# A hypergraph node pass that adds x minus PSUM instead of gathered rows, and a PReLU that ScalarE starts from PSUM

### Which function is being tuned?

```python
def _prelu(x, a):
    return jnp.where(x >= 0, x, a * x)

def _hconv(x, W, b, src, dst, n):
    xt = x @ W
    m = jax.ops.segment_sum(xt[src], dst, num_segments=n) * Binv[:, None]
    out = jax.ops.segment_sum(m[dst], src, num_segments=n) * Dinv[:, None]
    return out + b

h = _prelu(_hconv(x, W1, b1, src, dst, n), a)
h = _hconv(h, W2, b2, src, dst, n) + x
L1 = _prelu(h, a)
x = _layernorm(x + L1)          # and a second layer norm's scaling of the same rows
```

### What does the change do?

In hyp2 DVE writes the scaled and shifted half chunks back into row_ps in PSUM; ScalarE (ACT) forms neg = relu(-row) from there, by halves; and DVE joins, one round later in its program and by halves, res = neg * (1-a) + row. neg has two buffers in place of one, and DVE's order becomes shift(c), sum(c+1), bend(c). In node1 add no longer reads g_in: it waits for TensorE's three pairs and forms x - (2x+g) = -y in three instructions of 128x512, and ACT's Relu drops the factor -1.

```diff
@@ -794,7 +794,8 @@
 
         meta, keep, rows = sb("meta", [P, META], I32), sb("keep", [P, CH], BF16), sb("rows", [P, TPC, C])
         acc, res = sb("acc", [P, H, CH]), sb("res", [P, TPC, C])
-        neg = ctx.enter_context(nc.sbuf_tensor(f"{name}_neg", [P, TPC, C], F32))
+        neg = [ctx.enter_context(nc.sbuf_tensor(f"{name}_neg{u}", [P, TPC, C], F32)) for u in range(WB)]
+        bend_by = ctx.enter_context(nc.sbuf_tensor(f"{name}_bend_by", [P, 1], F32))
         turn_ps = [ctx.enter_context(nc.psum_tensor(f"{name}_turn{u}", [P, H, CH], F32)) for u in range(WB)]
         row_ps = [ctx.enter_context(nc.psum_tensor(f"{name}_row{u}", [P, TPC, C], F32)) for u in range(WB)]
         loaded = [Tally(nc, f"{name}_loaded{u}", 32) for u in range(SL)]
@@ -803,8 +804,8 @@
         turned = Tally(nc, f"{name}_turned", H, lead=SL)
         summed = Tally(nc, f"{name}_summed", H, lead=SL)
         mapped = Tally(nc, f"{name}_mapped", 2, lead=SL)
-        affine = Tally(nc, f"{name}_affine")
-        bent = Tally(nc, f"{name}_bent")
+        affine = Tally(nc, f"{name}_affine", 2)
+        bent = Tally(nc, f"{name}_bent", 2)
         kept = Tally(nc, f"{name}_kept", 1, lead=SL)
         stored = [Tally(nc, f"{name}_stored{u}", 16) for u in range(SL)]
         zeroed = nc.alloc_semaphore(f"{name}_zeroed")
@@ -878,6 +879,8 @@
 
             @block.vector
             def _(dve):
+                if prelu:
+                    dve.tensor_scalar(bend_by[:], k.slope[:], -1.0, 1.0, ALU.mult, ALU.add)
                 dve.memset(acc[SL - 1][:], 0.0).then_inc(zeroed, 1)
                 summed.open(dve)
                 dve.wait_ge(zeroed, 1)
@@ -894,38 +897,63 @@
                                                acc[(u - 1) % SL][:, h, CH - 1:CH], ALU.mult, ALU.add
                                                ).then_inc(summed.sem, 1)
 
+                def shift_half(c, u, n):
+                    dve.wait_ge(mapped.sem, mapped.at(c, n + 1))
+                    for t in (2 * n, 2 * n + 1):
+                        factor = meta[u][:, INV + t:INV + t + 1].bitcast(F32) if scaled else 1.0
+                        to = row_ps[u % WB] if prelu else res[u]
+                        ins = dve.scalar_tensor_tensor(to[:, t, :], row_ps[u % WB][:, t, :], factor, bias[:],
+                                                       ALU.mult, ALU.add)
+                    return ins
+
                 def keep_chunk(c, u, turn):
                     if later(turn):
                         dve.wait_ge(stored[u].sem, stored[u].at(turn - 1))
-                    for t in range(TPC):
-                        if t % 2 == 0:
-                            dve.wait_ge(mapped.sem, mapped.at(c, t // 2 + 1))
-                        factor = meta[u][:, INV + t:INV + t + 1].bitcast(F32) if scaled else 1.0
-                        ins = dve.scalar_tensor_tensor(res[u][:, t, :], row_ps[u % WB][:, t, :], factor, bias[:],
-                                                       ALU.mult, ALU.add)
-                    if not prelu:
-                        ins.then_inc(kept.sem, 1)
-                        return
-                    ins.then_inc(affine.sem, 1)
-                    dve.wait_ge(affine.sem, affine.at(c))
-                    dve.wait_ge(kept.sem, kept.at(c - 1))
-                    dve.tensor_scalar(neg[:], res[u][:], 0.0, k.slope[:, 0:1], ALU.min, ALU.mult).then_inc(bent.sem, 1)
-                    dve.wait_ge(bent.sem, bent.at(c))
-                    dve.scalar_tensor_tensor(res[u][:], res[u][:], 0.0, neg[:], ALU.max, ALU.add).then_inc(kept.sem, 1)
+                    shift_half(c, u, 0)
+                    shift_half(c, u, 1).then_inc(kept.sem, 1)
+
+                def shift_chunk(c, u, turn):
+                    for n in range(2):
+                        shift_half(c, u, n).then_inc(affine.sem, 1)
+
+                def bend_chunk(c, u, turn):
+                    if later(turn):
+                        dve.wait_ge(stored[u].sem, stored[u].at(turn - 1))
+                    for n in range(2):
+                        at = slice(2 * n, 2 * n + 2)
+                        dve.wait_ge(bent.sem, bent.at(c, n + 1))
+                        ins = dve.scalar_tensor_tensor(res[u][:, at, :], neg[u % WB][:, at, :], bend_by[:, 0:1],
+                                                       row_ps[u % WB][:, at, :], ALU.mult, ALU.add)
+                    ins.then_inc(kept.sem, 1)
 
                 def step(c, u, turn):
+                    if prelu:
+                        shift_chunk(c, u, turn)
                     sum_chunk(c + 1, (u + 1) % SL, turn + (u + 1) // SL)
-                    if bias is not None:
+                    if prelu:
+                        bend_chunk(c, u, turn)
+                    elif bias is not None:
                         keep_chunk(c, u, turn)
                 sum_chunk(0, 0, 0)
                 rounds(dve, NCH - 1, SL, step, peel=1)
-                if bias is not None:
-                    keep_chunk(NCH - 1, (NCH - 1) % SL, (NCH - 1) // SL)
+                last_chunk = (NCH - 1, (NCH - 1) % SL, (NCH - 1) // SL)
+                if prelu:
+                    shift_chunk(*last_chunk)
+                    bend_chunk(*last_chunk)
+                elif bias is not None:
+                    keep_chunk(*last_chunk)
 
             @block.scalar
             def _(act):
                 if bias is None:
                     kept.open(act)
+
+                def lower_chunk(c, u):
+                    for n in range(2):
+                        at = slice(2 * n, 2 * n + 2)
+                        act.wait_ge(affine.sem, affine.at(c, n + 1))
+                        act.activation(neg[u % WB][:, at, :], row_ps[u % WB][:, at, :], ACT.Relu, scale=-1.0
+                                       ).then_inc(bent.sem, 1)
 
                 def weigh(c, u, turn):
                     act.wait_ge(gathered[u].sem, gathered[u].at(turn))
@@ -944,6 +972,8 @@
                             ins = act.activation(res[u][:, t, :], row_ps[u % WB][:, t, :], ACT.Copy,
                                                  scale=meta[u][:, INV + t:INV + t + 1].bitcast(F32) if scaled else 1.0)
                         ins.then_inc(kept.sem, 1)
+                    if prelu:
+                        lower_chunk(c, u)
                     act.wait_ge(kept.sem, kept.at(c))
                     act.dma_start(out[bass.ds(c * CH, CH), :].rearrange("(t p) f -> p t f", p=P), res[u][:]
                                   ).then_inc(stored[u].sem, 16)
@@ -1687,7 +1717,7 @@
                     at = (slice(0, parts), slice(0, tiles))
                     act.wait_ge(added.sem, added.at(g))
                     act.wait_ge(ready.sem, ready.at(g - 2))
-                    act.activation(half[u % 2][at], res[u][at], ACT.Relu, scale=-1.0).then_inc(bent.sem, 1)
+                    act.activation(half[u % 2][at], res[u][at], ACT.Relu).then_inc(bent.sem, 1)
 
                 def root_again(g, u, turn, parts, tiles):
                     act.wait_ge(var2_ok.sem, var2_ok.at(g))
@@ -1750,7 +1780,9 @@
                 def add(g, u, turn, parts, tiles):
                     at = (slice(0, parts), slice(0, tiles))
 
-                    if dense is None:
+                    if hyper:
+                        dve.wait_ge(loaded[u].sem, loaded[u].at(turn))
+                    elif dense is None:
                         dve.wait_ge(gathered[u].sem,
                                     gathered[u].at(turn) if tiles == G else gathered[u].at(turn, 16 * tiles))
                     else:
@@ -1764,8 +1796,12 @@
                             dve.tensor_tensor(res[u][0:parts, 2 * n:2 * n + w, :], y_ps[n][0:parts, 0:w, :],
                                               g_in[u][0:parts, 2 * n:2 * n + w, :], ALU.add).then_inc(added.sem, 1)
                     else:
-                        dve.wait_ge(loaded[u].sem, loaded[u].at(turn))
-                        dve.tensor_tensor(res[u][at], g_in[u][at], x[u][at], ALU.add).then_inc(added.sem, PAIRS)
+                        for n in range(npairs(tiles)):
+                            w = len(pair_tiles(n, tiles))
+                            dve.wait_ge(mapped.sem, mapped.at(g, n + 1))
+                            ins = dve.tensor_tensor(res[u][0:parts, 2 * n:2 * n + w, :], x[u][0:parts, 2 * n:2 * n + w, :],
+                                                    both_ps[u % 2][n][0:parts, 0:w, :], ALU.subtract)
+                        ins.then_inc(added.sem, PAIRS)
 
 
                 def join(g, u, turn, parts, tiles):
```

### What did one profiled run look like?

The page is one execution under the profiler, slowest core; times in us unless marked ns, Lnnn a source line. Parts: engine busy times, 40 slices in busy tenths (PEclk is TensorE's granted clock), DMA queues, the critical chain, the costliest instruction groups (busy, mean ns, idle before and its releaser), DMA issues. The chain is left out here.

```text
span 6676.9 us, 92207 instructions
## 1 busy us (share of the span) xinstructions
PE 5136.3 (77%) x21184; PEld 3207.7 (48%) x21184; DVE 4864.1 (73%) x11263; ACT 2892.7 (43%) x6180; POOL 3615.6 (54%) x3741
## 2 busy tenths in 40 slices
PE   7899828999998988656855777677777668999665
PEld 2444414444446877545744222233333257677555
DVE  8777755666665764596466999766666657999898
ACT  0688812222224763101300677455555522333577
POOL 0466616665550007676766777656666566777000
PEclk9999959999998999867977888888888889999777
DMA  8122212222227987676766788412222167676898
GB/s 314 36 41 40 41 45 78 74 74 73 72 63 260 363 311 217 194 200 185 228 200 201 292 296 297 173 55 70 68 67 69 59 187 217 221 230 223 295 335 301
DMA packets 573104, 1129.41 MB, mean 169 GB/s; under 512 B 167964, under 2 KB 390258, under 8 KB 572996
## 3 DMA queue, kind: packets, MB, share of 16 engines
q1 hardware_dynamic: 232476, 378.73, 19.5%
q10 hardware_dynamic: 186960, 436.48, 17.1%
q0 software_dynamic: 153568, 313.14, 15.8%
HBM read 710.82 MB, written 490.04 MB: 180 GB/s over the span
## 5 line engine op out<-in xcount | busy, mean ns | idle before, releaser
L1606 POOL DMA_INDIRECT node_g<-sums,node_idx x782 | 880.6, 1126 | 279.9 <-issue 233.2
L893 DVE TENSOR_TENSOR_SCAN hyp_acc<-hyp_keep,hyp_acc,hyp_turn 128x512 f32<-128x512 bf16 x392 | 480.0, 1266 | 379.9 <-PE hyp_turn L851 379.7
L832 POOL DMA_INDIRECT hyp_rows<-sums,hyp_meta x588 | 619.1, 1053 | 248.7 <-issue 165.3
L851 PE MATMUL hyp_turn<-ident,hyp_rows 128*128 128x128 f32 x1568 | 271.0, 329 | 376.1 <-DMA hyp_rows<-sums,hyp_meta 317.2
L832 POOL DMA_INDIRECT hyp_rows<-nodes,hyp_meta x196 | 195.6, 998 | 520.5 <-DMA hyp_keep<-keep_dst 463.2
L944 ACT ACTIVATE hyp_res<-hyp_row,hyp_meta 128x256 f32<-128x256 f32 x392 | 164.2, 470 | 701.0 <-PE hyp_row L864 701.0
L851 PEld LDWEIGHTS hyp_turn<-ident,hyp_rows 128*128 128x128 f32 x1568 | 216.1, 168 | 441.2 <-DMA hyp_rows<-sums,hyp_meta 306.3
L1717 ACT ACTIVATE node_res<-node_res,node_shift,node_rstd 128x256 f32<-128x256 f32 (+1 forms) x782 | 397.7, 587 | 67.6 <-DVE node_shift L1806 67.6
L1953 POOL DMA_INDIRECT nodes<-gat_dst_rows,gat_meta x196 | 246.0, 1255 | 306.4 <-ACT gat_dst_rows L2092 255.9
L864 PE MATMUL hyp_row<-w_W,hyp_acc 128*128 128x256 f32 x1568 | 362.0, 385 | 0.0
L1065 POOL DMA_INDIRECT att_src_rows<-in_x_dram,att_meta x196 | 208.5, 1064 | 261.6 <-PE att_turn L1129 115.3
(11 more groups left out here) (396 smaller groups left out, 14265.8 us busy)
## 6 DMA issues: line engine op xcount, KB each, us to landing
sums<-hyp_res ACTq DMA_DIRECT2D x196, 512.0 KB, 3.6
nodes<-node_res ACTq DMA_DIRECT2D x130, 768.0 KB
node_x<-nodes SPq DMA_DIRECT2D x130, 768.0 KB
delta<-fill_rows ACTq DMA_DIRECT2D x65, 768.0 KB
node_x<-in_x_dram SPq DMA_DIRECT2D x65, 768.0 KB
node_g<-delta SPq DMA_DIRECT2D x65, 768.0 KB
nodes<-node_twice ACTq DMA_DIRECT2D x65, 768.0 KB
rooted<-node_res ACTq DMA_DIRECT2D x65, 768.0 KB
```

Of the source, the lines that this page charges most:

```text
L832: pool.indirect_dma_start(out=rows[u][:, t, :], out_offset=None, in_=table, in_offset=bass.IndirectOffsetOnAxis(ap=meta[u][:, IDX + t:IDX ...
L851: ins = pe.transpose(turn_ps[u % WB][:, h, t * P:(t + 1) * P], rows[u][:, t, h * P:(h + 1) * P], k.ident[:])
L893: dve.tensor_tensor_scan(acc[u][:, h, :], keep[u][:], turn_ps[u % WB][:, h, :], acc[(u - 1) % SL][:, h, CH - 1:CH], ALU.mult, ALU.add).the ...
L1606: pool.indirect_dma_start(out=g_in[u][0:parts, j, :], out_offset=None, in_=sums, in_offset=bass.IndirectOffsetOnAxis(ap=idx[u][0:parts, j: ...
```

### How fast was the old version?

| what | value |
|---|---|
| time, median of 3 runs | 6666.7 us (6660.37 to 6681.4) |
| profiled execution, time / span | 6678.59 us / 6676.9 us |
| busy over the span | PE 77%, DVE 73%, POOL 54%, ACT 43% |
| hyp2, 2786 to 3080 us: busy | DVE 286.70, POOL 219.26, PE 165.73 us of 294.00 |
| node1, 3650 to 4250 us: busy | DVE 542.58, POOL 456.24, PE 418.89, ACT 411.89 us of 600.00 |
| node1, add of two groups in a row begins at | 3902.06 and 3911.24 us |
| node1, DVE idle just before these | 0.40 and 0.51 us, until the gather landed |
| PE in node1, a short group of 12 matmuls | 3830.38 to 3835.79 us |
| DVE, 128x512 f32 sum of PSUM and SBUF (L1764, in another pass) | 683 ns median |
| gathers of POOL in hyp4, a sum pass without PReLU (3300 to 3650 us) | 998 ns mean |

### Faster or slower?

Slower: a run takes 0.63% more time than it did.

The changed kernel takes 6712.1 us median (6710.6 to 6713.7), the kernel before 6669.3 us beside it (6660.4 to 6681.4): a ratio of 1.0063, 95% interval 1.0046 to 1.0080, slower by 0.63%. The profiled execution took 6711.23 us.

What follows compares the result with a forecast made beforehand. hyp2 was taken as bound by VectorE with POOL close behind, node1 after the change by a closed loop through TensorE in long groups. Terms of -22 and +33 us gave +11 us, 6678 us, range 6648 to 6706.

Steps and rivals of the forecast that it cites:

- The PReLU pass: hyp2: two joins of 740 ns replace instructions of 758 and 1225 ns in 49 chunks, counted as -22 us.
- POOL's gathers get faster: hyp2: gathers fall from 1171 ns towards 998; node1: POOL is freed to about 7.8 us a round.
- five at 1.0 and one at 2.3 us: node1 before the change: gather durations said to make the 1188 ns mean, the slow one beside the two-operand add.
- The closed loop: node1: add waits for TensorE, which waits for the join before; a long group's round takes 10.1 us.
- A round with a short group: node1: TensorE's short group of 5.4 us hides behind VectorE's own 9.0 us.
- How often the group is long: node1: some six TensorE groups in ten are long, mean round 9.65 us, +33 us over 65 groups.
- The round of before: node1 before the change: POOL and VectorE both fill a period of 9.15 us.
- The sum: Whole kernel: hyp2's -22 us and node1's +33 us make +11 us, 6678 us.
- The way to the other side: node1: TensorE keeps short groups, VectorE's 9.0 us saves 10 us; with hyp2 6635 us; faster given 0.14.

Runs made afterwards that it cites:

- the PReLU part alone: Changed kernel with node1's add and ScalarE's Relu factor put back, leaving only the hyp2 change: 6642.9 us, ratio 0.9950 to the kernel before.
- one move: Changed kernel with only VectorE's add of group g+1 moved behind join of group g in node1: 6693.6 us, ratio 1.0033 to the kernel before.

### Why was the prediction wrong?

**The main cause, shown.** The kernel became 43 us slower, with about +68 us in the hypergraph node pass and -32 us in the PReLU pass; with the PReLU part alone it took 6642.9 us, 69 us less than with both. In the node pass the new add made a closed loop: VectorE's add of group g+1 waits for TensorE's last pair of that group, the join of group g (the instructions that put the PReLU together) stands behind the add in program order, and TensorE may start group g+2 only after that join. The round then takes 7.1 us of TensorE, 0.7 of the last subtraction, 0.2 of small instructions and 2.1 of join, 10.09 us. Over the whole pass the mean round went from 9.00 to 9.99 us, 64.6 us over 65 rounds; another 3.5 us lie ahead of the first add, which begins 23.3 us after the pass before has ended its last scale-and-shift, against 19.8. Two runs show that it took both, the closed loop and TensorE's long groups. With five extra matmuls in TensorE's idle time, and the loop left as it is, its granted clock rose from 0.84 to 1.00 of full speed and the kernel took 6640.5 us in place of 6712.1. With VectorE's add moved behind its join and ScalarE's norm moved ahead of its bend (the Relu that waits for the add), half of TensorE's groups still long and the clock at 0.87, it took 6627.3 us. The same extra matmuls in the kernel before, where add did not wait for TensorE, changed nothing (ratio 0.9997, interval 0.9987 to 1.0006).

**The PReLU pass: right direction, too small.** The prediction put two joins of 740 ns in the place of 758 and 1225 ns, and counted -22 us (its own sum gave -24); the PReLU part alone measured -32 us. The mis-sized term is the joins: 740 ns is the length of one instruction, but starts follow one another sooner. In a round after the change the two joins begin at 2907.12 and the next instruction, a scale-and-shift, at 2908.42, 1.30 us for both and not 1.48; before, the two instructions filled 1.93 us (2906.42 to 2908.35). That is 0.63 us for each of 49 chunks, 31 us. The lines, from the changed kernel and then from the one before (start us, us, engine, line):

```profile
2907.12 1.38 DVE L925 SCALAR_TENSOR_TENSOR hyp_res<-hyp_neg,hyp_bend_by,hyp_row 128x512 f32<-128x512 f32 x2
...
2908.42 1.73 DVE L905 SCALAR_TENSOR_TENSOR hyp_row<-hyp_row,hyp_meta,row_b 128x256 f32<-128x256 f32 x4
```
```profile
2906.42 0.75 DVE L912 TENSOR_SCALAR hyp_neg<-hyp_res,slope 128x1024 f32<-128x1024 f32 x1
2907.21 1.23 DVE L914 SCALAR_TENSOR_TENSOR hyp_res<-hyp_res,hyp_neg 128x1024 f32<-128x1024 f32 x1
2907.60 1.71 POOL L832 DMA_INDIRECT hyp_rows<-sums,hyp_meta  x1 [0.30 <-issue]
2908.35 2.45 DVE L893 TENSOR_TENSOR_SCAN hyp_acc<-hyp_keep,hyp_acc,hyp_turn 128x512 f32<-128x512 bf16 x2
```

**POOL's gathers get faster: right, both times.** 1171 to 998 ns in the PReLU pass, 1188 to 1031 ns in the node pass. (The prediction's five at 1.0 and one at 2.3 us would make 1217 ns; with five at 1.0 the slow one took 2.1 on average.) In the lines above the gather that runs beside the two-input instruction L914 takes 1.71 us; alone it takes 1.00. The Trainium skill, "SBUF — State Buffer", section "SBUF: two separate sides", has VectorE and GpSimd share a port pair under an exclusive lock, taken among others by a VectorE instruction with two SBUF inputs against a GpSimd one that reads SBUF; the trace agrees, with 1.71 against 1.00 us. In the PReLU pass the faster gathers were needed: with 0.3 us of issue each, four took 5.9 us of a chunk before (the prediction wrote 5.8) and take 5.2 now, and the chunks went from 5.9 to 5.3 us. In the node pass they were worth nothing, as POOL then waited 138 us for ScalarE's fill of its buffers.

**The closed loop: right, length and all.** The forecast of 10.1 us for a round with a long TensorE group was met (10.09). A round with a short group took 8.7 us, where 9.0 had been put down.

**How often the group is long: the step that failed.** The prediction took six long groups in ten from the trace of before and kept that share, which gave a mean round of 9.65 us and +33 us. The share was read rightly (39 of 65 groups), but after the change 58 of 65 were long, the mean round was 9.99 us, and the pass cost +68 us. The share was not a property of the matmuls but of the waits ahead of them. Before, the arrival of the gathers set the waits, mean 2.6 us and scattered from 0.6 to 4.2; of the 25 groups behind a wait of about 3.0 us or more 24 were long. The loop put 55 of 64 waits at 2.97 to 3.15 us, and the granted clock over the pass fell from 0.88 to 0.84, a mix of the two levels 1.2 and 2.4 GHz. With the idle time filled, 64 of 65 groups were short, at full clock. The Trainium skill, "TensorE: Matmul & The Clock Gate", section "What's actually happening", says the gate is set by how busy the engine has been recently; the fillers agree, 0.84 to 1.00. Given the loop, the wait of each round was known beforehand: it is the 3.0 us of subtraction, small instructions and join, and with it the number of long groups was the thing to bound, at 65 of 65, or 62 us by the prediction's own rounds, rather than to copy.

**The round of before: misread as well.** The prediction took 9.15 us for it, about the distance of two adds (9.18 us); the mean over the pass was 9.00. So of the 35 us missed in the node pass some 22 are the share of long groups (9.99 against 9.65 us, 65 times), 10 the round of before (9.00 against 9.15), and 3.5 the later first add.

**The sum.** The forecast was +11 us with an upper end of 6706; the +35 us missed on the node pass outweighed the 10 us missed on the other. The profiled spans differ by 32.6 us and the medians by 42.8; the profiled execution of the kernel before, at 6678.6 us, lay near the top of its own range (6660.4 to 6681.4), and the interval of the ratio covers both.

**The way to the other side** named beforehand, TensorE on short groups and VectorE's own pace, was not what happened, but it is what the extra matmuls brought about: 6640.5 us, where 6635 had been named.

### What carries over to other kernels?

When a step is made to read another engine's result, write down the loop that this closes: from the moment the producer may start, through the consumer and whatever stands behind it in program order, back to the producer, and compare its sum with the busiest engine's work. A loop can often be opened by moving one instruction group in program order, but follow the next loop too: here one move gave 18 us and the pair of moves 85 us. And the duration of a TensorE group is not a constant to be copied: a change that fixes its idle time in each round also changes its clock.

### What did the hardware show that was not expected?

Work whose result is thrown away made the kernel 72 us faster: five extra matmuls a group raised the granted clock of the pass from 0.84 to 1.00 and cut the twelve matmuls of a group from 7.1 to 5.4 us. And in the PReLU pass POOL's gather was held back by the VectorE instruction with two SBUF inputs (1.71 us), hardly by the SBUF-to-SBUF one with a single tensor input (L912), which began 0.16 us behind its gather (1.04 us). That is not so everywhere: in the node pass of the changed kernel all 24 gathers of over 1.2 us began after VectorE's row of six SBUF-to-SBUF instructions with a single tensor input (L1867) had begun, and ran beside it:

```profile
3692.32 1.65 DVE L1867 TENSOR_SCALAR node_twice<-node_res,node_rstd 128x256 f32<-128x256 f32 x6
3692.36 1.73 POOL L1636 DMA_INDIRECT node_g<-sums,node_idx  x1 [0.30 <-issue]
```

That the order of the two starts decides is read from these rows alone; no run tests it.
